# Input sums on VectorE, low parts on GpSimd, weight sums in earlier slots

### What is the reference?

```python
def _L0_conv_ref(coeffs, W, b, threshold):
    gate = jax.nn.sigmoid(jnp.einsum('bcnd,ed->bcne', coeffs, W) + b)
    gated = coeffs * gate
    return jnp.where(jnp.abs(gated) < threshold, jnp.float32(0.0), gated)

def _gn(v, G=32, eps=1e-5):
    g = v.reshape(B_, H_, W_, G, C_ // G)
    m = jnp.mean(g, axis=(1, 2, 4), keepdims=True)
    s = jnp.var(g, axis=(1, 2, 4), keepdims=True)
    return ((g - m) / jnp.sqrt(s + eps)).reshape(v.shape)

x = x + _L0_conv_ref(_gn(x), L0_conv_W, L0_conv_b, L0_conv_threshold)
...
```

### Which lines change?

The differences T1 to T4 move from GpSimd to VectorE, and from step 1 on all low parts of the input are made by GpSimd; T4's second half stands one slot earlier. TensorE goes through a tile in three passes (high x high, low weight x high, high x low) in place of three matmuls for each of four blocks, and waits for a high part and a low part apart. The weight loads and sums of the first quarter of layer 1 stand in earlier slots. GpSimd waits for VectorE's low weights at two more places.

```diff
-LOW_ON_POOL = {(A11_B11, 1), (A12_B21, 1), (S2_T2, 0), (S2_T2, 1), (S1_T1, 0), (S3_T3, 0), (S3_T3, 1), (S4_B22, 1),
-               (A22_T4, 0), (A22_T4, 1)}
...
-T_SLOT = {(T1, 0): -7, (T1, 1): -6, (T2, 0): -2, (T2, 1): 0, (T3, 0): 4, (T3, 1): 5, (T4, 0): 6, (T4, 1): 9}
+T_SLOT = {(T1, 0): -7, (T1, 1): -6, (T2, 0): -2, (T2, 1): 0, (T3, 0): 4, (T3, 1): 5, (T4, 0): 6, (T4, 1): 8}
...
-FIRST_PREP = {"load": [1], "sum": [6, 7], "scale": [8], "combine": [13, 14, 15, 18], "high": [12, 14, 17, 21],
+FIRST_PREP = {"load": [-SLOTS], "sum": [1, 2], "scale": [8], "combine": [13, 14, 15, 18], "high": [12, 14, 17, 21],
...
         @block.tensor
         def _(pe):
+            passes = [(w, n, k) for w, n in ((w_hi, n_hi), (w_lo, n_hi), (w_hi, n_lo)) for k in range(QUARTER)]
+
             def tile(step, phase, e):
...
-                for k in range(QUARTER):
-                    if e == 0 and k % 2 == 0:
-                        wait_low(pe, step, phase, k // 2)
...
-                    for w, n in ((w_hi, n_hi), (w_hi, n_lo), (w_lo, n_hi)):
-                        last = nc.tensor.matmul(
...
+                for w, n, k in passes:
+                    if e == 0 and k % 2 == 0 and w is w_hi:
+                        if n is n_hi:
+                            pe.wait_ge(hi_ready, split_pair(step, phase, k // 2))
+                        else:
+                            wait_low(pe, step, phase, k // 2)
...
+                    if e == 0 and k == 0 and n is n_hi and step % layer_steps == 0 and layer > 0:
+                        pe.wait_ge(w_reloaded[0 if w is w_hi else 1][phase], 16 * layer)
+                    last = nc.tensor.matmul(
...
         @block.vector
...
-            def low_part(step, phase, pair):
...
+            def t1(step, b):
+                wait_normed(dve, step, B11, b)
+                wait_normed(dve, step, B12, b)
+                if step > 1:
+                    wait_low(dve, step - 1, S3_T3, b)
+                else:
+                    dve.wait_ge(w_lo_ready, first_weights_done(0))
+                nc.vector.tensor_tensor(t_a[:, 2 * b:2 * b + 2, :], normed(B12, step, b), normed(B11, step, b),
+                                        ALU.subtract).then_inc(t_ready[T1], 1)
...
+                for at, t, b in t_of(slot):
+                    if t == T1:
+                        t1(at, b)
...
         @block.gpsimd
...
                 elif order == 2:
+                    if layer > 0:
+
+                        pool.wait_ge(w_lo_ready, weights_done(layer, e, 1))
                     pool.wait_ge(w_combined, done_before(layer, e, 2))
...
                 for split in splits_of(slot, LOW_SLOT):
-                    if split[1:] in LOW_ON_POOL:
-                        low_part(*split)
+                    low_part(*split)
...
-                for at, t, b in t_of(slot):
...
+                for layer, e, part in preps_of(slot - 1, "low"):
+                    if part == 2:
+
+                        pool.wait_ge(w_lo_ready, weights_done(layer, e, part))
                 post = post_of(slot - 1)
                 if post:
                     add(*post)
```

More of the change, by code:

```diff
@@ L307, in first_in_slot @@
             return [entry for entry, at in table.items() if at == slot]
[L309 to L314, removed]
         def wait_low(engine, step, phase, pair):
-            engine.wait_ge(lo_pool if (phase, pair) in LOW_ON_POOL else lo_dve, low_count(step, phase, pair))
+            engine.wait_ge(lo_pool, len(FIRST_LOW_ON_POOL) + split_pair(step, phase, pair) - 8)
         def wait_first_low(engine, quarter, pair):
@@ L521, in tile @@
                 quarter = (PHASES * step + phase) % N_RING
-                for k in range(QUARTER):
-                    if e == 0 and k % 2 == 0:
-                        wait_low(pe, step, phase, k // 2)
-                    if step == 1 and k == 0 and phase in (S2_T2, S1_T1, S3_T3, S4_B22):
-                        pe.wait_ge(w_lo_ready, weights_done(0, e, {S2_T2: 2, S4_B22: 2, S3_T3: 3, S1_T1: 4}[phase]))
-                    if e == 0 and k == 0 and step % layer_steps == 0 and layer > 0:
-                        pe.wait_ge(w_reloaded[0][phase], 16 * layer)
-                        pe.wait_ge(w_reloaded[1][phase], 16 * layer)
-                    for w, n in ((w_hi, n_hi), (w_hi, n_lo), (w_lo, n_hi)):
-                        last = nc.tensor.matmul(
-                            banks[:, bank(step, phase, e // 2).start + e % 2, :],
-                            w[:, phase, e, k * P:(k + 1) * P], n[:, quarter, k, :],
-                            start=(k == 0 and w is w_hi and n is n_hi), stop=(k == QUARTER - 1 and w is w_lo))
+                for w, n, k in passes:
[4 more added lines that the diff above has]
+                            wait_low(pe, step, phase, k // 2)
+                    if step == 1 and k == 0 and w is w_hi and n is n_hi and phase in (S2_T2, S1_T1, S3_T3, S4_B22):
+                        pe.wait_ge(w_lo_ready, weights_done(0, e, {S2_T2: 2, S4_B22: 2, S3_T3: 3, S1_T1: 4}[phase]))
+                    if e == 0 and k == 0 and n is n_hi and step % layer_steps == 0 and layer > 0:
+                        pe.wait_ge(w_reloaded[0 if w is w_hi else 1][phase], 16 * layer)
+                    last = nc.tensor.matmul(
+                        banks[:, bank(step, phase, e // 2).start + e % 2, :],
+                        w[:, phase, e, k * P:(k + 1) * P], n[:, quarter, k, :],
+                        start=(k == 0 and w is w_hi and n is n_hi), stop=(k == QUARTER - 1 and n is n_lo))
                 last.then_inc(products, 1)
@@ L550, in first_tile @@
                 bank_of = (1 - i // 2 % 2) * QUARTER + e
[L551 to L560, removed]
+                for w, n, k in passes:
+                    if e == 0 and k % 2 == 0 and w is w_hi:
+                        if n is n_hi:
+                            pe.wait_ge(hi_ready, first_split_pair(quarter, k // 2))
+                        else:
+                            wait_first_low(pe, quarter, k // 2)
+                    if i < 4 and k == 0 and n is n_hi:
+                        pe.wait_ge(w_hi_ready if w is w_hi else w_lo_ready, weights_done(0, e, i // 2))
+                    last = nc.tensor.matmul(
+                        banks[:, bank_of, :], w[:, phase, e, k * P:(k + 1) * P], n[:, FIRST_RING[quarter], k, :],
+                        start=(i % 2 == 0 and k == 0 and w is w_hi and n is n_hi),
+                        stop=(i % 2 == 1 and k == QUARTER - 1 and n is n_lo))
                 last.then_inc(products, 1)
@@ L877, in first_low_part, with t2, t3, t4 @@
                                         ALU.subtract).then_inc(lo_dve, 1)
-            def low_part(step, phase, pair):
[L880 to L883, removed]
+            def t1(step, b):
[3 more added lines that the diff above has]
+                    wait_low(dve, step - 1, S3_T3, b)
+                else:
+                    dve.wait_ge(w_lo_ready, first_weights_done(0))
+                nc.vector.tensor_tensor(t_a[:, 2 * b:2 * b + 2, :], normed(B12, step, b), normed(B11, step, b),
+                                        ALU.subtract).then_inc(t_ready[T1], 1)
+            def t2(step, b):
+                wait_normed(dve, step, B22, b)
+                if step > 1:
+                    wait_low(dve, step - 1, A22_T4, b)
+                else:
+                    dve.wait_ge(w_lo_ready, first_weights_done(1))
+                dve.wait_ge(t_ready[T1], t_count(step, b))
+                nc.vector.tensor_tensor(t_b[:, 2 * b:2 * b + 2, :], normed(B22, step, b), t_a[:, 2 * b:2 * b + 2, :],
+                                        ALU.subtract).then_inc(t_ready[T2], 1)
+            def t3(step, b):
+                wait_low(dve, step, S1_T1, b)
+                nc.vector.tensor_tensor(t_a[:, 2 * b:2 * b + 2, :], normed(B22, step, b), normed(B12, step, b),
+                                        ALU.subtract).then_inc(t_ready[T3], 1)
+            def t4(step, b):
+                wait_normed(dve, step, B21, b)
+                wait_low(dve, step, S2_T2, b)
+                rows = t_b[:, 2 * b:2 * b + 2, :]
+                nc.vector.tensor_tensor(rows, normed(B21, step, b), rows, ALU.subtract).then_inc(t_ready[T4], 1)
             def scale_weights(layer, e):
@@ L985, in _ @@
                     scale_weights(layer, e)
-                for split in splits_of(slot, LOW_SLOT):
-                    if split[1:] not in LOW_ON_POOL:
-                        low_part(*split)
+                for at, t, b in t_of(slot):
+                    if t == T1:
+                        t1(at, b)
+                    if t == T2:
+                        t2(at, b)
+                    if t == T3:
+                        t3(at, b)
+                    if t == T4:
+                        t4(at, b)
                 for part in first_in_slot(slot, FIRST_LOW_WEIGHT_SLOT):
@@ L1040, in first_low_part @@
```

### What does the profiler show before the change?

The page is one execution under the profiler, slowest core; times in us unless marked ns, Lnnn a source line. Parts: engine busy times, 40 slices in busy tenths (PEclk is TensorE's granted clock), DMA queues, the critical chain, the costliest instruction groups (busy, mean ns, idle before and its releaser), DMA issues. The chain is left out here.

```text
span 2418.3 us, 32812 instructions
## 1 busy us (share of the span) xinstructions
PE 2347.5 (97%) x10864; PEld 1065.9 (44%) x10864; DVE 2030.6 (84%) x2681; ACT 1975.6 (82%) x3422; POOL 1855.6 (77%) x1401
## 2 busy tenths in 40 slices
PE   6899999999999999999999999999999999999997
PEld 3344444444444444444444444444444444444443
DVE  8798998989889898898988989899897787877764
ACT  6879788788797889888788887988878977877963
POOL 3778778787787877788778787877878777778763
PEclk9999999999999999999999999999999999999998
DMA  5668686678976778766997767878688767667755
GB/s 209 161 168 203 169 213 168 188 205 216 288 192 176 190 192 210 198 179 163 259 270 197 203 157 207 205 178 210 172 246 234 201 157 183 157 153 196 183 113 131
DMA packets 244203, 465.66 MB, mean 193 GB/s; under 512 B 16448, under 2 KB 37952, under 8 KB 244032
## 3 DMA queue, kind: packets, MB, share of 16 engines
q1 hardware_dynamic: 174400, 329.32, 38.6%
q0 software_dynamic: 69632, 134.23, 34.0%
HBM read 307.25 MB, written 156.24 MB: 192 GB/s over the span
## 5 line engine op out<-in xcount | busy, mean ns | idle before, releaser
L531 PE MATMUL banks<-n_hi,w_hi 128*128 128x512 f16 x3472 | 1316.0, 379 | 22.1 <-POOL n_lo L1033 22.1
L531 PE MATMUL banks<-n_lo,w_hi 128*128 128x512 f16 x3472 | 1315.9, 379 | 0.0
L531 PE MATMUL banks<-n_hi,w_lo 128*128 128x512 f16 x3472 | 1315.9, 379 | 0.0
L654 ACT ACTIVATE n<-xs,coef 128x128 f32<-128x128 f32 x2016 | 837.9, 499 | 65.0 <-DVE coef L856 65.0
L636 ACT ACTIVATE banks<-banks,bias,z_scale 128x512 f32<-128x512 f32 x512 | 361.1, 741 | 262.5 <-DVE banks L784 251.6
L531 PEld LDWEIGHTS banks<-n_hi,w_hi 128*128 128x128 f16 x3472 | 339.7, 98 | 435.3 <-POOL n_lo L1033 28.5
L531 PEld LDWEIGHTS banks<-n_hi,w_lo 128*128 128x128 f16 x3472 | 339.7, 98 | 409.7
L531 PEld LDWEIGHTS banks<-n_lo,w_hi 128*128 128x128 f16 x3472 | 339.7, 98 | 407.0
L826 DVE SCALAR_TENSOR_TENSOR gated<-banks,threshold,gated 128x1024 f32<-128x1024 f32 x256 | 328.4, 1283 | 123.1 <-ACT banks L644 120.4
L1027 POOL DMA_DIRECT2D gated<-out_t x192 | 235.7, 1227 | 205.8 <-DVE gated L826 201.8
L837 DVE BATCH_NORM_STATS2 stats<-xs 128x6 f32<-128x256 f32 x1024 | 353.7, 413 | 11.2 <-DMA xs<-x_t 5.9
(11 more groups left out here) (96 smaller groups left out, 2108.8 us busy)
## 6 DMA issues: line engine op xcount, KB each, us to landing
out_t<-gated SPq DMA_DIRECT2D x256, 512.0 KB, 6.1
xs<-out_t SPq DMA_DIRECT2D x192, 512.0 KB, 6.1
gated<-out_t POOLq DMA_DIRECT2D x192, 512.0 KB, 7.1
xs<-x_t SPq DMA_DIRECT2D x64, 512.0 KB, 6.0
gated<-x_t POOLq DMA_DIRECT2D x64, 512.0 KB, 7.4
landed<-w_t SPq DMA_DIRECT2D x24, 512.0 KB, 4.6
w_split<-split_hi SPq DMA_DIRECT2D x84, 128.0 KB, 4.8
w_split<-split_lo SPq DMA_DIRECT2D x84, 128.0 KB, 2.1
```

The source lines that it names most:

```text
L531: last = nc.tensor.matmul(banks[:, bank(step, phase, e // 2).start + e % 2, :], w[:, phase, e, k * P:(k + 1) * P], n[:, quarter, k, :], st ...
L654: last = nc.scalar.activation(of_sample(to, s), of_sample(src, s), ACT.Identity, scale=coef[:, b % 2, 0, col:col + 1], bias=coef[:, b % 2, ...
```

### How fast was the old version?

| what | value |
|---|---|
| time, median of 3 runs | 2423.44 us (2423.09 to 2425.31) |
| the profiled execution's own time | 2419.88 us |
| span in the profile | 2418.3 us |
| mean granted TensorE clock | 0.994 |
| TensorE matmul busy | 2347.5 us (97%), 10864 instructions |
| VectorE busy | 2030.6 us (84%) |
| ScalarE busy | 1975.6 us (82%) |
| GpSimd busy | 1855.6 us (77%) |

### What was predicted before the run?

The prediction took TensorE to bound the kernel, so only its gaps could come back: weight sums about 11.5 us, low parts 16 to 20, first tile 2 to 3, about 31 us off 2423.4, giving 2392 us, range 2382 to 2413.

### What happened to the run time?

The kernel now needs 1.3% less time.

The changed kernel takes 2391.61 us in the median (2389.95 to 2393.11) beside 2423.27 us for the kernel before: ratio 0.9867, 95% interval 0.9854 to 0.9881, or 31.7 us less. The profiled execution took 2392.19 us, its span is 2390.4 us, and the mean granted clock is 0.996.

A forecast was written before the change was run, and what follows sets the result against it.

The forecast's parts named there:

- the term for the weight sums: TensorE's 11.0 us wait for ScalarE's sums of next layer's weights, about 11.5 us lost, should close with sums five slots earlier.
- the largest term: TensorE's 22.1 us of waits for GpSimd's low parts: lighter GpSimd and later demand for low parts give 16 to 20 us back.
- TensorE bounds, and only its gaps can come back: Outside the two ends TensorE is busy 99% of the time; the change matters where it fills gaps or opens new ones.
- VectorE pays 4 to 7 us a step: In 31 steps VectorE takes eight differences at 1.2 to 1.6 us, less four low parts at about 1.5: adds 4 to 7.
- The weight low parts wait for GpSimd: VectorE's weight low parts, 5751 ns against about 1.3 us in the first layer, give back about what the differences cost.
- The first tile, 2 to 3 us: First tile waits 5.3 us for its low part; running its eight other products first gives 2 to 3 us back.
- The way to slower: Weight low parts stay long, VectorE fills up, TensorE waits 2 us or more in each of 24 steps: 2440 us; slower 0.07.

### Why the prediction came out right in its sum and wrong in its cause

The prediction said 31 us less; 31.7 were measured. Most of its terms do not stand as it gave them, so that the sum met the measured time so closely is partly luck: the term for the weight sums was too large, and the largest term came back by another cause than the one named.

The main cause of the gain is the pair of waits that hold GpSimd back while VectorE makes the low parts of the prepared weights. Added to the old kernel alone they took 27.7 us off (2424.4 to 2396.8 us); taken out of the changed kernel they put 27.2 us back (2418.8 us). Without them one such operation of VectorE, which takes 1.27 us undisturbed, stood for 10.30 us beside four operations of GpSimd, and all that VectorE releases came late. That the waits work by freeing VectorE is borne out by a third kernel: with only the wait for one of these operations taken out of the changed kernel, that operation rose from 1.27 to 4.75 us and the time to 2407.9 us. How long such operations may stand before TensorE loses depends on what else VectorE has to do, and was not measured: with the waits alone, and VectorE busy 1983.7 us in all, they still stood 142.4 us and cost nothing that shows; with the changed kernel's load on VectorE, 151.0 us of them went with 23.2 us of waits.

Point by point:

- **TensorE bounds, and only its gaps can come back.** Right. VectorE's extra 65.5 us of busy time cost TensorE no wait in the 31 steps but what may lie in the one of 3.3 us at the start.
- **The waits for low parts, 16 to 20 us back, because GpSimd gets lighter and the low part is asked for later.** The size was right: the 31 steps took 19.3 us less in the profiles. The step that failed is the cause. It read "TensorE waits for GpSimd" as "GpSimd has too much to do". GpSimd did get 298.8 us lighter, but with its work as heavy as before and the rest of the change kept, the kernel took 2389.0 us and TensorE did not wait after 160 us; with the lighter GpSimd and the new order, but without its two waits, TensorE waited 23.2 us and the kernel took 2418.8 us. GpSimd was late because its inputs were late. The new order is worth about 3 us at most: with the old one the kernel took 2394.4 us, beside 2391.6.
- **VectorE pays 4 to 7 us a step.** Right: 389.1 us for the differences, less 182.0 us for the low parts it gave up, is 207.1 us, or 6.7 us in each of 31 steps. One of the four differences, T4, lay above the 1.2 to 1.6 us that the prediction gave, at 2.16 us.
- **The weight low parts wait for GpSimd and will give back as much as the differences cost.** The reading of the 10.30 us was right (the operation ended 1.09 us after GpSimd's last, not 1.05). It was mis-used: it stood as a refund for VectorE, where it was the main source of the later waits. The refund is 133.4 us (207.0 to 73.6), two thirds of the cost.
- **The wait for the weight sums, 11.5 us.** Right mechanism, too large. Alone the earlier slots brought 4.9 us. A wait of 3.2 us stays where the one of 11.0 was. Step 1 then starts 7.7 us earlier, with fresh waits of 1.30 and 1.46 us in it, and a stretch at a granted clock of 0.91 holds 72 matmuls where 82 stood.
- **The first tile, 2 to 3 us.** Too large: it starts 1.3 us earlier (17.9 in place of 19.2 us), and the second tile only 0.5 us (24.6 in place of 25.1). None of it is to be seen at the end of the first step in two kernels that both have the earlier sums: the old one with these sums alone, in the old order, and the changed one without GpSimd's waits, in the new order, both enter step 1 at 116.0 us.
- **The way to slower**, VectorE filling up in the weight steps, did not come about with the waits in place. Its path was a real one all the same: without them TensorE waits 23.2 us, and the changed kernel ends within 5 us of the old one.

The move of the differences, which gives this change its name, brought nothing that shows: with it undone the kernel took 2389.0 us beside 2391.6, with overlapping intervals. Waits and sums, each put alone into the old kernel, already add up to 32.6 us (27.7 and 4.9), if they may be added; the two were not run together without the rest.

### What carries over to other kernels?

The engine that a wait names is not always the one to relieve: follow it back to the first operation that took much longer than the fastest of the same shape. When operations of VectorE with two inputs in SBUF stand for several microseconds while GpSimd runs without a pause, try a wait of GpSimd on that operation's semaphore just ahead of its next work. Here, added to the old kernel, 26.4 us of standing still on an engine with room took 27.7 us off the whole. Price each part of a bundled change by taking it out, since a sum can be right with its causes exchanged.

### What did the runs show of the hardware?

An operation of VectorE with two inputs in SBUF was held not only by the GpSimd operation that ran when it came, but by all that followed without a pause. The operation of 10.30 us began 0.16 us after the first of four GpSimd operations and ended 1.09 us after the last; in the changed kernel and in the one without the waits, it ended 1.10 and 1.09 us after GpSimd's last. The same holds for all low parts of prepared weights on whole pieces that took over 2 us, in the traces of all eight kernels: each ended 1.08 to 1.10 us after an operation of GpSimd. Undisturbed it takes 1.27 us. Half a piece, 0.75 us undisturbed, ended 0.55 us after GpSimd where it had stood for 2.61 us. So it seems to do its work only once GpSimd stops. The Trainium skill, in "SBUF — State Buffer", section "Who interferes with whom", says that a VectorE instruction with two SBUF inputs contends with a GpSimd instruction that reads SBUF; by its section "SBUF: two separate sides" the one that starts first keeps the ports that they share for its whole instruction, and the other is blocked. The traces agree that it is blocked outright, and show more: between two GpSimd operations the waiting one did not get in.

Not all such operations of VectorE fare alike: T4's took from 1.21 to 7.11 us and 2159 ns in the mean, T3's 1279 ns. Which of them meet a busy GpSimd may depend on the slots; this was not tested.

After some gaps TensorE also runs slower for a while. In the kernel before it was idle from about 80 to 90.65 us. The granted clock was 0.50 from 86 to 90 us, the level of 1.2 GHz, and 0.55 from 90 to 94 us, where 11 matmuls stand; the next 4 us have 1.00, the level of 2.4 GHz, and 20 matmuls. In the changed kernel the wait of 3.3 us ends at 130.43 us, and from 130 to 140 us the clock is 0.83 in the mean, with 37 matmuls; the next 10 us have 1.00 and 48. Some two of these eleven fall to the end of the wait, the others, about 2 us, to the clock. So such a gap costs more than the wait that the table shows. Not every one does: the changed kernel without GpSimd's waits has 17 waits after 160 us, the longest of 1.5 us, and the granted clock is 1.00 in stretches of 340 to 500 us from 160 to 2000 us.
